# Half of the local-window mask multiply handed from VectorE to GpSimd, with the projection schedule of the later phases moved

**Profile.** The page is one execution under the profiler, slowest core; times in us unless marked ns, Lnnn a source line. Parts: engine busy times, 40 slices in busy tenths (PEclk is TensorE's granted clock), DMA queues, the critical chain, the costliest instruction groups (busy, mean ns, idle before and its releaser), DMA issues.

```text
span 1248.6 us, 37433 instructions
## 1 busy us (share of the span) xinstructions
PE 1122.8 (90%) x16018; PEld 693.9 (56%) x16018; DVE 969.4 (78%) x1540; ACT 815.5 (65%) x1197; POOL 382.5 (31%) x536
## 2 busy tenths in 40 slices
PE   4488889898889989688999999999999999999985
PEld 3133434344445766455666666666666666666662
DVE  6969694869768688886887788778877887887755
ACT  3498898989878857355655665666566555656641
POOL 1203220201201014665533333343334333433310
PEclk8599999999999989898999999999999999999997
DMA  3113131022113541110211111111111100101102
GB/s 108 34 23 129 47 107 34 19 93 95 34 50 119 169 151 54 51 27 19 75 28 23 28 28 23 28 28 23 28 23 28 27 22 21 34 22 23 28 6 68
DMA packets 41684, 61.71 MB, mean 49 GB/s; under 512 B 7440, under 2 KB 16816, under 8 KB 41520
## 3 DMA queue, kind: packets, MB, share of 16 engines
q1 hardware_dynamic: 39728, 58.44, 16.0%
q10 hardware_dynamic: 1792, 0.87, 0.3%
HBM read 22.61 MB, written 16.78 MB: 32 GB/s over the span
## 4 chain that ended last, share of the span: by engine, by line
PE 52%; DVE 4%; ACT 2%; issue 1%; DVEq 0%; ACTq 0%
PE psum L1374 9%; PE psum L1510 7%; PE psum L1463 6%; PE psum L1485 5%; PE psum L1449 5%; PE psum L1384 4%; PE psum L1394 4%; PE psum L1536 3%; PE psum L1471 2%; PE psum L1434 2%; PE psum L1406 2%; ACT ffn_probs L1693 2%; PE psum L1440 1%; PE psum L1414 1%; PE psum L1502 1%
## 5 line engine op out<-in xcount | busy, mean ns | idle before, releaser
L863 ACT ACTIVATE att_probs<-psum 128x1024 f32<-128x1024 f32 x352 | 335.2, 1027 | 39.0 <-PE psum L721 38.8
L1804 POOL TENSOR_TENSOR ffn_rot<-ffn_rot,ffn_rot_sin 128x512 f32<-128x512 f32 x128 | 160.0, 1271 | 373.4 <-DVE ffn_rot L1835 373.4
L762 PE MATMUL psum<-att_probs,att_v 128*32 128x256 f32 (+3 forms) x3072 | 178.1, 346 | 3.8 <-DVE att_probs L1056 3.2
L721 PE MATMUL psum<-att_q_stack,att_k_parts 64*128 64x512 bf16 (+2 forms) x1472 | 134.4, 276 | 42.0 <-ACT att_probs L863 30.8
L721 PEld LDWEIGHTS psum<-att_q_stack,att_k_parts 64*128 64x128 bf16 x1472 | 45.6, 95 | 141.5 <-ACT att_probs L863 103.6
L1686 ACT ACTIVATE ffn_max_t<-psum 68x128 bf16<-68x128 bf16 x64 | 17.5, 273 | 156.8 <-PE psum L1422 156.6
L762 PEld LDWEIGHTS psum<-att_probs,att_v 128*32 128x32 f32 x3072 | 79.5, 110 | 63.5 <-issue 38.9
L1056 DVE TENSOR_TENSOR att_probs<-att_probs,att_causal_mask 128x1024 f32<-128x1024 f32 (+1 forms) x80 | 94.8, 1201 | 25.7 <-ACT att_probs L863 25.4
L1693 ACT ACTIVATE ffn_probs<-psum 128x1024 f32<-128x1024 f32 x64 | 65.6, 1025 | 59.2 <-PE psum L1449 59.2
L1655 ACT ACTIVATE ffn_sq<-psum 128x512 f32<-128x512 f32 x128 | 74.6, 595 | 21.8 <-PE psum L1374 20.9
L1463 PEld LDWEIGHTS psum<-ffn_v_back,ffn_probs 128*64 128x64 f32 x1024 | 64.5, 137 | 31.8 <-ACT ffn_probs L1693 18.0
(11 more groups left out here) (225 smaller groups left out, 2404.0 us busy)
## 6 DMA issues: line engine op xcount, KB each, us to landing
ffn_v_back<-ffn_v SPq DMA_DIRECT2D x120, 130.0 KB, 2.4
att_q_stack<-q_rows SPq DMA_DIRECT2D x28, 512.0 KB, 3.7
q_rows<-att_q_high SPq DMA_DIRECT2D x21, 256.0 KB, 2.8
q_rows<-att_q_mid SPq DMA_DIRECT2D x21, 256.0 KB, 2.6
q_rows<-att_q_low SPq DMA_DIRECT2D x14, 256.0 KB, 3.6
xres<-in_hidden SPq DMA_DIRECT2D x4, 512.0 KB, 6.2
out<-ffn_qk_t SPq DMA_DIRECT2D x3, 512.0 KB, 3.2
tail_f_wqkv<-in_f_wqkv SPq DMA_DIRECT2D x1, 768.0 KB, 5.5
```

Of the source, the lines that this page charges most:

```text
L721: ins = T.matmul(psum[:, banks[i] + at:banks[i] + at + width], k_parts[rows, p % 3, j, key:key + P], q_stack[rows, turn % 2, j, q0:q0 + wi ...
L762: ins = T.matmul(psum[32 * g:32 * g + V_PAD, (4 + cc) * BANK + lo - cc * BANK: (4 + cc) * BANK + hi - cc * BANK], v_of(p, kt, g, shift), p ...
L863: act.activation(probs[:, n % E_BUFS, 2 * j:2 * j + 2, 0:width], ps2((step % 2) * 2).rearrange("p (h c) -> p h c", h=2)[:, :, 0:width], AC ...
L1804: steps.did(pool.tensor_tensor(out, out, halves(k.rot_sin[:, n % 2, :])[:, :, 1 - half, :], ALU.add), g["added"] if half else None)
```

**Old kernel.**

| | value |
|---|---|
| median of the runs | 1250.4 us |
| the profiled execution | 1250.4 us, span 1248.6 us, mean granted clock 0.966 |
| busy share of the span | PE 90%, DVE 78%, ACT 65%, POOL 31% |
| masks of local attention (L1051, DVE, 128x1024) | x32, first start 394.5, last 498.5 us |
| exponentials (L863, ACT, 128x1024) | x352, mean 1026 to 1027 ns |
| POOL tensor_tensor 128x512 in the feed-forward half (L1804) | x128, mean 1271 ns |

**Computes.**

```python
diff = i[:, None] - i[None, :]
mask = (diff >= 0) & (diff < WIN)          # WIN = 32
scores = einsum('bhqd,bhkd->bhqk', q, k) / sqrt(HD)
scores = where(mask, scores, -1e30)
probs = softmax(scores, axis=-1)           # 16 heads of 8, 4 key/value heads
o = einsum('bhqk,bhkd->bhqd', probs, v)
...
x = hidden
x = x + global_latent_attn(rmsnorm(x, norm1_w), ...)
x = x + local_gqa_attn(rmsnorm(x, norm2_w), ...)
```

**Change tried.** In each of the 32 local units the 0/1 mask of head 3 is multiplied by GpSimd, that of head 1 by VectorE; each is 128x512, where VectorE did both as one 128x1024. TensorE waits for both before it uses the values. On GpSimd the mask stands first in its tick, ahead of `shift`, `square`, `gate` and the others. Beside it the tables are changed: phase 6's projection starts at tick 126 instead of 122 and phase 7's at 152 instead of 151, with other steps inside phases 5, 6 and 7, and six entries of the output work are one to three ticks later. The transposes of q of phase 6 thereby go from tick 143 to 148.

```diff
-QKV_AT = (-12, 2, 32, 53, 82, 101, 122, 151)
-OUT_AT = ((24, 41, 62, 69), (74, 88, 93, 96), (99, 114, 117, 120), (130, 147, 148, 149),
-          (156, 159, 163, 164), (165, 167, 169, 170), (172, 174, 177, 178))
+QKV_AT = (-12, 2, 32, 53, 82, 101, 126, 152)
+OUT_AT = ((24, 41, 62, 69), (74, 88, 93, 96), (99, 114, 117, 123), (130, 147, 149, 150),
+          (157, 160, 163, 164), (165, 167, 169, 170), (172, 174, 177, 178))
...
-             dict(square=0, reduce=9, transpose=9, evacuate=10, roots=10, refine=11, project0=11, copy0=11, scale0=12,
-                  project1=12, copy1=12, scale1=13, head_square=13, cos=14, head_reduce=16, sin=17, add=18,
-                  head_roots=17, newton=19, rotate=21, k_split=23, q_transpose=24, q_hi=24, q_lo=25, k_transpose=26,
-                  k_hi=26, k_lo=27),
-             dict(square=0, reduce=7, transpose=7, evacuate=8, roots=8, refine=9, project0=9, copy0=9, scale0=10,
-                  project1=10, copy1=10, scale1=11, head_square=11, cos=11, head_reduce=13, sin=14, add=15,
-                  head_roots=15, newton=16, rotate=18, k_split=19, q_transpose=21, q_hi=21, q_lo=22, k_transpose=23,
-                  k_hi=23, k_lo=24),
-             dict(square=0, reduce=1, transpose=0, evacuate=1, roots=2, refine=2, project0=2, copy0=2, scale0=3,
-                  project1=3, copy1=3, scale1=4, head_square=4, cos=4, head_reduce=5, sin=6, add=7, head_roots=6,
-                  newton=7, rotate=8, k_split=9, q_transpose=10, q_hi=10, q_lo=11, k_transpose=11, k_hi=11, k_lo=12))
+             dict(square=0, reduce=9, transpose=10, evacuate=11, roots=13, refine=14, project0=17, copy0=17,
+                  scale0=18, project1=18, copy1=18, scale1=19, head_square=19, cos=19, head_reduce=19, sin=20, add=20,
+                  head_roots=22, newton=27, rotate=28, k_split=30, q_transpose=30, q_hi=30, q_lo=31, k_transpose=32,
+                  k_hi=33, k_lo=33),
+             dict(square=0, reduce=9, transpose=9, evacuate=10, roots=10, refine=10, project0=11, copy0=11,
+                  scale0=12, project1=12, copy1=12, head_square=13, scale1=13, cos=13, head_reduce=15, sin=16,
+                  head_roots=17, newton=18, add=17, rotate=19, k_split=20, q_transpose=22, q_hi=22, q_lo=23,
+                  k_transpose=25, k_hi=25, k_lo=26),
+             dict(square=0, transpose=0, reduce=1, evacuate=1, roots=2, refine=2, project0=2, copy0=2, scale0=3,
+                  project1=3, copy1=3, cos=4, scale1=4, head_square=4, head_reduce=5, sin=6, head_roots=6, add=7,
+                  newton=7, rotate=8, k_split=9, q_transpose=9, q_hi=9, q_lo=10, k_transpose=10, k_hi=10,
+                  k_lo=11))
...
+    masked, masked_rest = sem("masked"), sem("masked_rest")
...
+    local_upto = [sum(phase_of(i) == 1 for i in range(n + 1)) for n in range(n_units)]
+    def local_row(n, head):
+        return probs[:, n % E_BUFS, head, :]
+    DVE_HEAD, POOL_HEAD = 1, 3
...
@@ gpsimd, first in the loop over the ticks n
+                if 0 <= n < n_units and phase_of(n) == 1:
+                    pool.wait_ge(exp_done, STEPS * (n + 1))
+                    rows = local_row(n, POOL_HEAD)
+                    pool.tensor_tensor(rows, rows, local_seen(keep.local_mask, n), ALU.mult).then_inc(masked_rest, 1)
...
@@ tensor, values(n, j)
                     if is_masked(n):
                         pe.wait_ge(masked, masked_upto[n])
+                    if a == 1:
+                        pe.wait_ge(masked_rest, local_upto[n])
...
@@ vector
                     if phase_of(n) == 1:
-                        rows = probs[:, n % E_BUFS, 1::2, :]
-                        seen = local_seen(keep.local_mask, n).rearrange("p (o c) -> p o c", o=1)
-                        c.did(V.tensor_tensor(rows, rows, widen(seen, list(rows.shape)), ALU.mult), masked)
+                        rows = local_row(n, DVE_HEAD)
+                        c.did(V.tensor_tensor(rows, rows, local_seen(keep.local_mask, n), ALU.mult), masked)
```

More of the change, by code:

```diff
@@ L447, in attention_stream @@
     scores_done, exp_done, pv_done = sem("scores"), sem("exp"), sem("pv")
-    masked = sem("masked")
+    masked, masked_rest = sem("masked"), sem("masked_rest")
     ot_copied, o_in_psum, o_ready = sem("ot_copied"), sem("o_in_psum"), sem("o_ready")
```

**Outcome.** The edit cost 0.83% of the run time.

The changed kernel takes 1261.5 us (median, 1258.25 to 1261.7) against 1250.55 us for the kernel before in the same runs: 1.0083 times as long, 95% interval 1.0064 to 1.01, or some 10 us slower. The profiled execution took 1260.0 us with a span of 1258.2 us.

The account below looks back on a forecast made before the run. TensorE was taken to bound most of the local part, except from 430 to 460 us. Terms: -5 -1.5 +2 -1 +3.5 = -2, and a little more from VectorE's slack: 1247.5 us, between 1240 and 1254.5.

Parts of the forecast that it names:

- the relief of VectorE: Local masks: the change takes about half of 41.8 us from VectorE, some 20 us, 5 to 6 of it from 430 to 460 us.
- the way to the other side: GpSimd and VectorE slow each other; end costs 6 us, stretch from 430 returns only 2: 1254 us; chance of slower 0.22.
- The stretch where VectorE sets the pace: From 430 to 460 us: 5 of TensorE's 6.9 idle us come back, and about 1.5 us from a higher clock.
- The moved tables: Phase 6's q transposes leave the global part: about 2 us added to the local part, about 1 given back in the global.
- The end: End of attention: masks 172 and 173 around GpSimd's gate and shift make the transposes begin 3 to 4 us later.

**Why the prediction was wrong.**

**The main cause.** A GpSimd multiply that reads SBUF and most of VectorE's operations on SBUF tiles don't run side by side: the second waits for the first. So half of the mask on GpSimd relieved VectorE of next to nothing and made its other work longer. With the multiply on GpSimd left out and all else as changed, the kernel took 1246.4 us (0.9971 of the kernel before); with it 1261.5 us (1.0083). Put on a spare tile that nobody waits for it cost just as much (1.0082). On a spare tile in only 19 of the 32 local units (146 to 164 of 144 to 175), in which GpSimd has no other work, it still cost 8.5 us of what are 14 by the ratios; there the same 171 instructions of VectorE took 11.8 us more, while ScalarE was busy no longer (85.96 against 85.66 us). That part is shown to be VectorE's held-up time. The other 5.4 us come with the masks of the 13 remaining units, where GpSimd also has its Newton step, gate (the gated residual) and shift (of the normalised rows); how much of them is VectorE held up and how much GpSimd itself late, the runs don't part.

The cost reached TensorE through its waits for VectorE's side work: two long ones of 11.6 us in all and one of 3.3, where the kernel before had one of 3.5. Not all of that is GpSimd's doing. With the new tables and the mask whole on VectorE the two are 9.8 us already, and the kernel takes 1.0016 of the time before; GpSimd's masks take them to 11.6 and bring most of the 3.3.

**Step that failed: the relief of VectorE.** The prediction took about 20 us of 41.8 us of masks off VectorE, half for half. Measured, the masks fell by 5.4 us, to 36.4, as the half multiply takes 0.69 us where it starts first and up to 1.76 us where GpSimd started just before it, 1145 ns on average. And the other work of VectorE grew. Windows from the first local unit to the feed-forward half, first with the new tables and the mask whole on VectorE, then the changed kernel:

```profile
384.57:511.17 126.60, 101.25 (x2423) 80.48 (x2453) 98.58 (x171) 85.96 (x110) 28.38 (x15) 0.96 0.33 107
```

```profile
384.43:520.53 136.10, 102.91 (x2424) 81.86 (x2453) 103.09 (x172) 85.72 (x110) 73.27 (x47) 0.94 0.31 100
```

With half of each mask gone VectorE is busy 4.5 us longer, 103.09 against 98.58 (the 172nd instruction begins only as the window ends). The same operations in the same order show where: the masks are some 5 us shorter, and ten others come out 0.9 to 1.1 us longer each. Two of the groups by line and shape, with the mask whole on VectorE and then in the changed kernel:

```profile
L1115 DVE TENSOR_TENSOR att_rot<-att_rot,att_rnorm 128x1024 f32<-128x1024 f32 x2 | 4.1, 2027 | 0.6 <-POOL att_rnorm L134 0.4
...
L1100 DVE TENSOR_TENSOR att_rot<-att_qk,att_rope_a 128x640 f32<-128x640 f32 x4 | 3.1, 819 | 0.0
```

```profile
L1126 DVE TENSOR_TENSOR att_rot<-att_rot,att_rnorm 128x1024 f32<-128x1024 f32 x2 | 5.1, 2548 | 1.6 <-POOL att_rnorm L134 1.4
...
L1111 DVE TENSOR_TENSOR att_rot<-att_qk,att_rope_a 128x640 f32<-128x640 f32 x4 | 4.2, 1088 | 0.0
```

The multiply by the norms went from 2027 to 2548 ns and the rotation from 819 to 1088 ns on average, with nothing changed in them. The prediction had named this as the way to the other side, from a gate that took 4.04 us in the kernel before, but only as a rival and with 1254 us, 7.5 us too little: it took 6 us for the end and 2 us back, left out its own +1 us for the tables, and still had VectorE gain time. It read that row as GpSimd being slowed and didn't ask what a GpSimd multiply right beside each of the 32 masks does to VectorE. The trace of the kernel before had a sign of it: 27 of its 32 masks took 1.2 us and four took 1.8 to 2.2, each of these beside a GpSimd operation. The last of them stood beside a shift that ran from 496.87 to 499.21 us:

```profile
498.46 1.82 DVE L1051 TENSOR_TENSOR att_probs<-att_probs,att_local_mask 128x1024 f32<-128x1024 f32 x1
```

The Trainium skill, page "SBUF — State Buffer", section "Who interferes with whom", says that VectorE with two SBUF inputs and a GpSimd operation that reads SBUF contend for a pair of ports that is locked for the whole instruction, so that the second one blocks; this trace agrees (0.69 and 1.78 us where VectorE starts first, 1.28 and 1.76 us where GpSimd does). The same section says that a reduction never contends on this chip, and the reduction that kept its 2.38 us beside a GpSimd multiply agrees.

**The stretch where VectorE sets the pace.** The prediction was right that VectorE holds TensorE up around 430 to 460 us, where it works on the urgent projection of phase 7 (the last of the local part). It expected 6.5 us back there, 1.5 of them from the clock. TensorE's longest wait for VectorE in it grew from 3.55 to 7.36 us (5.9 with the new tables and the mask whole on VectorE). The granted clock over 450 to 460 us fell from 0.81 to 0.66, over 430 to 450 it rose from 0.92 to 1.00, so over the 30 us nothing came back from it. Units 152 to 164 took 49.3 us instead of 45.9. Even with GpSimd's multiply left out they took 43.4, 2.5 us less than before, so the gain was oversized too: VectorE's other operations were most of the queue, and a TensorE wait of 4.25 us remained.

**The moved tables.** Forecast at about +1 us (2 added in the local part, 1 given back). Alone they cost 2.0 us, ratio 1.0016. The two terms were each far larger than forecast: the first local unit starts 4 to 6 us earlier, and the eight units behind it take 30.4 us instead of 24.0, as phase 6's chain now runs on VectorE there, beside the masks, and TensorE waits 3.96 us for it. (Of the output work's entries five are later, not six.) The forecast had priced TensorE's transposes and not VectorE's part of the chain. Together with the split this same stretch takes 33.4 us, while the split with the old tables takes 24.1 there: the tables bring more VectorE work into the very ticks in which GpSimd's masks hold it up. That fits the parts costing 4 and 2 us alone and 10 us together.

**The end.** The prediction had the transposes of sequence 0 start 3 to 4 us later, with mask 172 (that of unit 172) ahead of GpSimd's gate and mask 173 behind its shift, and both happened: TensorE waited 3.44 us for mask 173, and counted from unit 164 the transposes start some 4 us later. From unit 164 to the feed-forward half the changed kernel took 5.1 us longer (53.4 against 48.3), where the sum had 3.5. This step held in mechanism and roughly in size, and it is the smaller part: 5.1 of the 11.8 us by which the feed-forward half begins late. With both heads back on VectorE from unit 166 on the kernel was still 0.66% slower than before, and with TensorE's wait taken away 0.82%. With the old tables, where the split alone cost 4 us, nearly all of the loss lies at this end (53.3 us against 48.3).

**What stays open.** How much TensorE's wait for mask 173 is worth alone: 3.44 us in the changed kernel's trace, nothing that the timed runs could tell from zero. How the 5.4 us of the 13 units beside GpSimd's other work divide between the two engines. And a GpSimd mask started at a time when VectorE is idle wasn't tried.

**What to carry to other kernels.**

Before work goes from VectorE to GpSimd, look in the trace for places where both already run at once and read the length of both operations, not only of the one that seems slowed: if they exclude each other, the moved work still takes VectorE's time, at GpSimd's longer duration. Price such a move as what VectorE loses during the other engine's operation, for all of its instructions that fall beside it. Here a reduction and operations with an input in PSUM lost nothing, so work of that kind is what could stand beside a GpSimd multiply; no run tried it. An operation left out altogether gives the upper bound of what moving it can bring; here that bound was 4 us, and the split got none of it.

**What the runs showed of the hardware.**

- A 128x512 f32 multiply beside the other engine: VectorE 0.69 us and GpSimd 1.78 us where VectorE started 0.05 us ahead; GpSimd 1.28 us and VectorE 1.76 us where GpSimd started 0.08 us ahead. The 128x1024 multiply on VectorE alone takes 1.22 us, so the pair split over both engines ends 1.8 us after its start, 0.6 us later than the whole on one.
- It holds for small operations as well: the 128x8 step of the Newton refinement, 0.16 us before, took 1.03 us beside a GpSimd multiply. The cast of 128x1024 from SBUF went from 0.69 to 1.61 us. A 128x8 operation with one input and constants went from 0.17 to 1.19 us. The reduction of 128x1280 was not held up, nor were the operations with an input in PSUM: 1.22 us for the 128x1024 addition and 0.69 us for the 128x1024 copy beside a GpSimd multiply, as elsewhere.
- After TensorE had stood for 7.36 us, eight transposes took 1.97 us, where they took 1.06 at the higher clock, and the granted clock over the 10 us from 450 us was 0.66, a mean between the levels of 2.4 and 1.2 GHz.
